# A four-layer graph network: the group loop of five engine programs written out as straight code

**Profiler page.** The page is one execution under the profiler, slowest core; times in us unless marked ns, Lnnn a source line. Parts: engine busy times, 40 slices in busy tenths (PEclk is TensorE's granted clock), DMA queues, the critical chain, the costliest instruction groups (busy, mean ns, idle before and its releaser), DMA issues.

```text
span 2368.3 us, 46182 instructions
## 1 busy us (share of the span) xinstructions
PE 2230.7 (94%) x16753; PEld 1232.3 (52%) x16753; DVE 1674.8 (71%) x2827; ACT 1018.8 (43%) x1649; POOL 952.8 (40%) x1438
## 2 busy tenths in 40 slices
PE   7899999999999999999999999999999999999977
PEld 4455555545555555555545555455555545555534
DVE  4686767767677776676867677776677867767765
ACT  3534434444444434444444344444444444344423
POOL 4253434425343353444434344253433434444332
PEclk9899999999999999999999999999999999999988
DMA  4200000000000100000000000100001000000000
GB/s 165 89 1 24 15 19 20 1 29 9 19 20 1 37 1 19 19 11 27 1 24 15 19 20 1 33 6 19 20 1 37 1 20 19 18 21 1 15 5 18
DMA packets 26410, 49.65 MB, mean 21 GB/s; under 512 B 3520, under 2 KB 3520, under 8 KB 26176
## 3 DMA queue, kind: packets, MB, share of 16 engines
q1 hardware_dynamic: 26176, 46.45, 6.0%
HBM read 29.66 MB, written 16.78 MB: 20 GB/s over the span
## 4 chain that ended last, share of the span: by engine, by line
PE 66%; DVE 19%; issue 9%; ACT 4%; POOL 1%; DVEq 0%; DMA 0%; SPq 0%; ACTq 0%; POOLq 0%
PE bank_p L272 39%; PE bank_b L272 14%; DVE pt_lo L1091 4%; PE bank_s L440 4%; DVE bn L957 4%; PE bank_b L330 2%; DVE q_lo L1049 2%; PE bank_b L374 2%; ACT pt_hi L730 2%; DVE work L1112 2%; DVE x_late L1116 2%; PE bank_w L448 1%; DVE ht_b_lo L971 1%; PE bank_w L413 1%; DVE ht_a_lo L971 1%
## 5 line engine op out<-in xcount | busy, mean ns | idle before, releaser
L1349 POOL TENSOR_SCALAR var_eps<-mean_var 128x1 f32<-128x1 f32 x320 | 78.1, 244 | 885.1 <-DVE mean_var L960 882.1
L272 PE MATMUL bank_p<-ht_a_hi,Q_hi 128*128 128x512 f16 x512 | 207.1, 404 | 48.4 <-issue 30.8
L1367 POOL TENSOR_TENSOR work<-work,row_max 128x512 f32<-128x512 f32 x128 | 133.4, 1042 | 193.9 <-DVE row_max L1078 193.7
L272 PE MATMUL bank_p<-ht_a_lo,Q_hi 128*128 128x512 f16 x512 | 205.9, 402 | 0.0
L272 PE MATMUL bank_p<-ht_a_hi,Q_lo 128*128 128x512 f16 x512 | 205.4, 401 | 0.0
L1091 DVE SCALAR_TENSOR_TENSOR pt_lo<-bank_w,pt_hi 64x512 f16<-64x512 f32 x256 | 176.3, 689 | 41.0 <-ACT pt_hi L730 37.2
L1352 POOL TENSOR_TENSOR rstd<-var_eps,neg_half 128x1 f32<-128x1 f32 x320 | 191.2, 598 | 26.6
L272 PE MATMUL bank_p<-ht_a_hi,K_hi 128*128 128x512 f16 x512 | 194.2, 379 | 4.8 <-DVE q_lo L1049 4.3
L272 PE MATMUL bank_p<-V_hi,ht_a_hi 128*128 128x512 f16 x512 | 194.1, 379 | 0.0
L272 PE MATMUL bank_p<-ht_a_lo,K_hi 128*128 128x512 f16 x512 | 194.0, 379 | 0.0
L272 PE MATMUL bank_p<-ht_a_hi,K_lo 128*128 128x512 f16 x512 | 194.0, 379 | 0.0
(11 more groups left out here) (171 smaller groups left out, 6030.0 us busy)
## 6 DMA issues: line engine op xcount, KB each, us to landing
x_in<-in_x_dram SPq DMA_DIRECT2D x64, 256.0 KB, 2.6
out_dram<-x_late SPq DMA_DIRECT2D x64, 256.0 KB, 2.0
x_mid<-in_L_gnn_weight_dram SPq DMA_DIRECT2D x1, 1024.0 KB, 7.5
x_late<-in_L_gnn_Wq_dram SPq DMA_DIRECT2D x1, 1024.0 KB, 10.8
work<-in_L_gnn_Wk_dram SPq DMA_DIRECT2D x1, 1024.0 KB, 13.0
x_mid<-in_L_gnn_Wv_dram SPq DMA_DIRECT2D x1, 1024.0 KB, 8.1
x_late<-in_L_gnn_w_qkv_dram SPq DMA_DIRECT2D x1, 1024.0 KB, 5.2
work<-in_L_gnn_w_qkv_dram SPq DMA_DIRECT2D x1, 1024.0 KB, 7.5
```

What stands on the lines that cost most here:

```text
L272: mm = pe.matmul(dst, lhs[a], rhs[b], start=(n == 0), stop=(n == 3 * len(pairs) - 1))
L1367: pool.tensor_tensor(heads, heads, row_max[:, t, :].unsqueeze(2).broadcast_to((P, H, N)), ALU.subtract).then_inc(sub_ready[L], 1)
```

**Starting point.**

| what | value |
|---|---|
| median of 3 runs | 2370.76 us (2364.77 to 2371.95) |
| span of the profiled execution | 2368.3 us |
| TensorE matmul busy (PE) | 2230.7 us, 94% |
| VectorE busy (DVE) | 1674.8 us, 71% |
| ScalarE busy (ACT) | 1018.8 us, 43% |
| GpSimd busy (POOL) | 952.8 us, 40% |
| mean granted TensorE clock | 0.970 |
| chain of work that ended last | PE 66%, DVE 19%, issue 9%, ACT 4%, POOL 1% |

**Task.**

```python
# layer 0: graph convolution
norm_adj = adj * deg_inv_sqrt[:, None] * deg_inv_sqrt[None, :]
out0 = norm_adj @ (h @ weight) + bias
# layer 1: relations, scaled by the norm of each row
rel = adj.T * ((h @ Wq.T) @ (h @ Wk.T).T)
out1 = (rel / norm(rel, axis=2)) @ (h @ Wv.T)
# layer 2: attention with 8 heads, masked by adj, then projection and a second norm
attn = softmax(where(adj == 0, -inf, q @ k.T * scale))
o = (attn @ v) @ w_proj + b_proj
out2 = o + (o - mu) * rsqrt(var + eps) * gamma + beta
# layer 3: attention with 8 heads and biases on q, k and v
out3 = softmax(q @ k.T / sqrt(64) + mask) @ v
```

**Modification.** In each of the five engine programs the hardware loop over groups 2 to 15 becomes a loop of the program that builds the kernel: the body is emitted fourteen times, with the group's number a constant. The loop registers, the arithmetic on them and the branches are gone. The order of the work, the semaphores and the values that are waited for, and the buffers are the same.

```diff
# SyncE
-            with sp.Fori(2, GROUPS) as i:
+            for i in range(2, GROUPS):
                 load_rows(i)
                 store_rows(i - 2)
# TensorE
             body(0, None, None)
             body(1, 0, None)
-            with pe.Fori(2, GROUPS) as i:
+            for i in range(2, GROUPS):
                 body(i, i - 1, i - 2)
             body(None, GROUPS - 1, GROUPS - 2)
             body(None, None, GROUPS - 1)
# ScalarE
-            with act.Fori(2, GROUPS) as i:
+            for i in range(2, GROUPS):
                 body(i, i - 1, i - 2)
# VectorE
-            with dve.Fori(2, GROUPS) as i:
+            for i in range(2, GROUPS):
                 body(i, i - 1, i - 2)
# GpSimd
-            with pool.Fori(2, GROUPS) as i:
+            for i in range(2, GROUPS):
                 body(i, i - 1, i - 2)
```

**Outcome.** The edit saved 3.4% of the run time.

The change made the kernel faster: 2287.98 us (2285.99 to 2288.84) against 2371.09 us before (medians of four runs each), a ratio of 0.9656 with a 95% interval from 0.9641 to 0.9670. That is 83 us, or 3.4%.

The account below looks back on a forecast made before the run. The prediction took TensorE to bound the loop. Idle time of 4.3 us plus clock of 3.2 us made 7.5 us for each of thirteen returns, 98 us together, giving 2273 us, range 2252 to 2310 us.

Parts of the forecast that it names:

- TensorE bounds the loop: In the loop over groups, TensorE sets the time: PE is busy 138.8 to 139.8 of about 146 us a pass.
- The pause is the return itself: At one loop return, the new pass's first matmul starts 3.25 us late with no releaser shown; the change removes the return.
- The register work ahead of the waits: Register work ahead of the loop's waits lies on TensorE's path and goes with the change; no separate size given.
- The pause brings the lower clock: Behind the pause at the loop's return, a first matmul of 0.61 us speaks of the lower of two clock levels.
- The price of the clock: Over each pass, mean clock 0.975 instead of 1.00 costs 2.5 per cent of 146 us, some 3.6, of which 3.2 counted.
- The idle time: In each pass PE idles 6.2 to 7.2 us; at the straight stretch's rate 2.4, a saving of about 4.3 us.
- Both terms: Per pass of TensorE's loop: about 4.3 us of idle time and 3.2 us of clock, together 7.5 us.
- The strongest way to the other side: Straight code on five engines lags in fetch; two pauses a pass add 98 us, about 2470 us; slower had chance 0.03.

**Why the prediction was right, and where a term was off.**

The forecast was 2273 us, from 2252 to 2310, and the kernel took 2288.0 us instead of 2371.1. The main cause of the measured 83 us is TensorE's own loop return. At each of thirteen returns its sequencer sat in a taken branch for 3.4 to 4.7 us, waited for code and issued nothing, and the matmuls behind the pause ran at the lower clock. Matmul by matmul, the pause makes 46.8 us and the slow matmuls 27.5 us, 74 of the 83.

- *TensorE bounds the loop, so what is taken from its path is gained.* Right. With its program alone straight and the other four looping, the kernel took 2315.6 us instead of 2368.0; with TensorE alone looping it took 2361.3 instead of 2369.0.
- *The pause is the return itself.* Right. In the loop, from 3.33 to 4.88 us passed between the start of the last matmul ahead of the return and that of the first behind it; in straight code it is 0.11 us. In a kernel that kept the loop and named the branch's target ahead of time, one return of thirteen took 0.46 us instead of some 3 us, with the same register work ahead of its waits; there neither pause nor low clock appeared. Near returns of an empty loop, put into straight code, took 0.21 us each (median) on the same engine. A long branch is thus neither register arithmetic nor the price of any taken branch; it goes with a far target. The queue that carries TensorE's code moved 157 packets with TensorE's loop and 134 without, and within each of the thirteen long branches at least one of its packets started and landed; at the short one it had landed 1.8 us ahead of the branch. With 3.5 us (median) for TensorE's far returns and 23 packets more, the loop's return is a wait for code here.
- *The register work ahead of the waits, which the change takes out too, lies on TensorE's path.* Not borne out for TensorE's own. The thirteen branches alone last 48.0 us, and the steps across the return 48.2 us. With TensorE alone looping, all of its register work stood, and yet the three other places in the pass gave back 9.9 of their 12.8 us; the remaining 3.1 also appeared in straight code with a pause put in. So what was lost at these places came from the other engines' loops and from the pause. Only about 1 us, at one more step of the pass, goes with TensorE's own program and with nothing else.
- *The pause brings the lower clock.* Right as a mechanism. Straight code with a pause of 4.8 us put in at the same thirteen places took 2366.5 us, 78.5 us more than without; the pauses alone make 62.1 of it, and the matmuls behind them 20.1, against small gains elsewhere. At one such place the granted clock was 0.62 over the 4.8 us of the pause and 0.64 over the 4.35 us behind it. A pause without a far return is thus enough to bring the lower level.
- *The price of the clock, 3.2 us for a pass.* Mis-sized, and it is the step that put the forecast 15 us too low: it measured 27.5 us over thirteen passes, 2.1 each, and 13 x 1.1 us are 14. The prediction multiplied a mean clock by the whole length of the pass. About 6.8 us at each return stood at the lower level, but TensorE was still in its pause for 2.4 of them (a clock of 0.67 over 3.57 us) and lost nothing by the clock. Only the matmuls behind it lost time, in one return some ten of them, from 947.17 to 951.4 us of the trace, at a pace of 0.43 us instead of 0.216: 10 x 0.21 = 2.1 us. This part of the pause was counted twice, as idle time and as time at a low clock.
- *The idle time, 4.3 us for a pass.* Right in size: the steps across the return gave 46.8 us, three other places 12.8, and one wait grew by 4.2, which makes (46.8 + 12.8 - 4.2) / 13 = 4.26 us. The pass itself was taken as 146 us; from return to return it is 143.6 us (803.61 to 947.17 in the trace), which changes the terms by under 2%.
- *Both terms lie on TensorE's path alone.* Incomplete. VectorE's loop had a late return as well, and it stood hidden behind TensorE's. From its branch to its next instruction 2.76 to 3.08 us passed, and at each of these returns a packet of code landed within the gap, 1.4 to 1.6 us behind the branch. With TensorE alone straight, VectorE's first operation of a pass came 1.5 us late and TensorE waited for it; 27.6 us of the gain were missing. With VectorE straight too the kernel took 2289.6 us, and all of it was there. How those 27.6 us divide between VectorE's return and the register work ahead of its waits was read by place only: in the trace 15.5 us at the wait just behind the return, 14 at others in the pass. No run separates them.
- *The strongest way to the other side, straight code that falls behind in its fetch.* It did not come: with all five straight the granted clock is 1.00 through the passes, PE is idle for 1.9 of 146 us, and fewer bytes of code are moved, 2.69 MB instead of 3.20.

It stays open why naming the target ahead of time made only one return of the profiled execution short. That was the slowest of eight executions (2366.0 us; the fastest took 2346.3), and no trace shows the others.

**What to carry to other kernels.**

Where an engine that bounds the kernel shows a gap at the same place of each pass with "issue" as its releaser, look at its branch: the record of the branch on the loop's line told the pause at once (3526 ns on TensorE), and a packet of the queue that carries code, within each of the thirteen long branches, told that they waited for code. In this kernel a loop cost time only on the engines whose returns are slow and whose work is waited for: writing out two of five programs gave the gain of all five (2289.6 against 2288.0 us), and the slow return of the second engine could be seen only in its sequencer's records until the first was gone. When a pause and a lower clock come together, price the clock by the matmuls that ran slowly, not by the mean clock over the pass: here 2.1 us for a pass, not 3.2.

**What the runs showed of the hardware.**

The same taken loop return had very different prices in the kernel before. From the branch to the next instruction of the sequencer, TensorE needed 3.4 to 4.8 us, VectorE 2.76 to 3.03 us, ScalarE 0.24 to 0.27 us, GpSimd 0.26 to 0.31 us and SyncE 0.16 to 0.18 us. The branch's own duration shows this on TensorE only; on VectorE the record says 63 ns, and the rest is a gap behind it. ScalarE's and GpSimd's passes are the shorter programs: by the trace 189 and 152 instructions a pass, sequencer's included, against 314 on VectorE and some 2220 records on TensorE. TensorE's code came in packets of 16 KB (2.57 MB in 157 packets), the code of the other queue in packets of 8 KB (0.63 MB in 77). That the first queue carries TensorE's code is read from the runs: it moved 157, 156 and 156 packets in the three kernels with TensorE's loop, and 134 in each of the four with its program straight, whatever the other engines did. The records of taken branches last 45 to 63 ns on the other four engines, 208 ns (median) for a near return on TensorE, and 3.4 to 4.7 us for its far returns.
